# Toeplitz rows staged by one load for four blocks, and x in eight slots for its first 16 blocks

**Trace summary.** How to read it: one execution, slowest core, us unless ns; L and a number is a source line. 1 busy time by engine, 2 the same in 40 slices (tenths; PEclk the granted TensorE clock), 3 DMA queues, 4 the chain that set the end, 5 groups by cost and what they waited for, 6 DMA issues and landing times.

```text
span 1171.0 us, 16169 instructions
## 1 busy us (share of the span) xinstructions
PE 1156.6 (99%) x6000; PEld 964.9 (82%) x6000; DVE 693.5 (59%) x1110; ACT 566.9 (48%) x836; POOL 351.9 (30%) x202
## 2 busy tenths in 40 slices
PE   8999999999999999999999999999999999999997
PEld 8899999975888888888888888888888888888886
DVE  6667776666555556556555655555556555555553
ACT  3555666575445354445354545445353545454431
POOL 4300005023133333333333333333333333333330
PEclk9999999999999999999999999999999999999999
DMA  9998787612022222222222222222222222222202
GB/s 280 301 308 276 254 258 244 215 37 81 1 72 95 89 85 90 72 72 72 72 72 72 72 72 72 72 86 92 86 89 77 72 72 72 72 72 72 72 36 72
DMA packets 73762, 130.13 MB, mean 111 GB/s; under 512 B 3904, under 2 KB 32064, under 8 KB 73728
## 3 DMA queue, kind: packets, MB, share of 16 engines
q1 hardware_dynamic: 73728, 129.65, 34.8%
HBM read 96.08 MB, written 33.55 MB: 111 GB/s over the span
## 4 chain that ended last, share of the span: by engine, by line
PE 95%; DVE 2%; DMA 2%; issue 0%; POOL 0%; ACT 0%; POOLq 0%; SPq 0%; DVEq 0%
PE bank L867 10%; PE bank L875 10%; PE bank L876 10%; PE bank L861 10%; PE bank L879 10%; PE bank L860 10%; PE bank L776 8%; PE bank L915 5%; PE bank L793 5%; PE bank L836 3%; PE bank L842 3%; PE bank L850 2%; PE bank L851 2%; PE bank L811 2%; PE bank L808 2%; PE bank L809 2%
## 5 line engine op out<-in xcount | busy, mean ns | idle before, releaser
L409 POOL TENSOR_TENSOR x_lo<-x_f,x_hi 128x512 fp32r<-128x512 f32 x128 | 161.8, 1294 | 588.3 <-ACT x_hi L504 588.3
L531 ACT ACTIVATE h_f<-z_f 128x512 f32<-128x512 f32 x128 | 80.9, 632 | 296.9 <-DVE z_f L717 296.9
L875 PE MATMUL bank<-wh_hi,hT_hi 128*128 128x512 f32 x512 | 200.8, 392 | 0.0
L876 PE MATMUL bank<-wh_lo,hT_hi 128*128 128x512 f32 x512 | 199.9, 390 | 0.0
L861 PE MATMUL bank<-wx_lo,x_hi 128*128 128x512 f32 x512 | 199.7, 390 | 0.0
L860 PE MATMUL bank<-wx_hi,x_hi 128*128 128x512 f32 x512 | 199.6, 390 | 0.0
L726 DVE TENSOR_TENSOR hT_lo<-bank,hT_hi 128x512 fp32r<-128x512 f32 x128 | 88.6, 692 | 186.7 <-ACT hT_hi L535 186.7
L717 DVE TENSOR_TENSOR z_f<-bank,b_rows 128x512 f32<-128x512 f32 x128 | 88.6, 692 | 132.3 <-PE bank L879 129.2
L403 POOL TENSOR_TENSOR x_lo<-x_f,x_hi 128x2048 fp32r<-128x2048 f32 x32 | 147.8, 4617 | 1.2 <-PE bank L776 1.1
L867 PE MATMUL bank<-wx_hi,x_lo 128*128 128x512 f32 x512 | 144.8, 404 | 0.4 <-POOL x_lo L409 0.4
L776 PE MATMUL bank<-ring 128*128 128x128 f32 x1024 | 136.0, 277 | 4.6 <-DMA ring<-x_rev 3.2
(11 more groups left out here) (90 smaller groups left out, 1631.8 us busy)
## 6 DMA issues: line engine op xcount, KB each, us to landing
ring<-x_rev SPq DMA_DIRECT2D x64, 512.0 KB, 5.1
x_f<-x_dtb SPq DMA_DIRECT2D x32, 1024.0 KB, 8.3
out<-x_f SPq DMA_DIRECT2D x31, 1024.0 KB, 5.6
ring<-hankel SPq DMA_DIRECT2D x44, 512.0 KB, 4.0
ring<-hankel SPq DMA_DIRECT2D x20, 128.0 KB, 4.8
wx_f<-Wx SPq DMA_DIRECT2D x1, 1024.0 KB, 8.4
wh_f<-Wh SPq DMA_DIRECT2D x1, 1024.0 KB, 8.5
out<-x_f SPq DMA_DIRECT2D x4, 256.0 KB, 2.2
```

Source lines behind the costliest of these rows:

```text
L409: nc.gpsimd.tensor_tensor(x1_lo[:, c], x1_f[par][:, c], f(x1_hi[:, c]), ALU.subtract)\
L531: nc.scalar.activation(h_f[:], z_f[:], ACT.Tanh).then_inc(h_ready, 1)
L875: nc.tensor.matmul(z, hT_hi[:, k], wh_hi[:, k], start=False, stop=False)
L876: nc.tensor.matmul(z, hT_hi[:, k], wh_lo[:, k], start=False, stop=False)
```

**Starting point.**

- median time: 1171.95 us
- profiled execution, its own time: 1172.83 us
- its span: 1171.0 us
- granted TensorE clock: 0.999
- PE busy: 1156.6 us (99%)
- VectorE, ScalarE, GpSimd busy: 59%, 48%, 30%
- chain that ended last: PE, DVE, DMA: 95%, 2%, 2%
- first stage, 0 to 42 us: convolution of blocks 0 to 15

**Computes.**

```python
B, T, D, N = 128, 128, 512, 64
# layer 0: a causal convolution of length 128 over time, one filter per channel, then a gated scan
conv = conv_b + sum(x_pad[:, k:k + T, :] * cond[k, :] for k in range(128))   # x_pad: 127 zeros ahead
proj = conv @ Wp + bp                       # [B, T, 2N]
B_t, C_t = softplus(proj[..., :N]), tanh(proj[..., N:])
u = x @ Ws + bs
state_t = decay * state_(t-1) + dt * B_t * u_t
x = x + (C_t * state_t) @ Wo + bo
# layer 1: a plain recurrence
h_t = tanh(h_(t-1) @ Wh + x_t @ Wx + b)     # h_0 = cond
out = x + h
```

**Change tried.** The last-quarter rows of four blocks now lie side by side in a DRAM array of their own (`low_rows`) and are loaded at once into 128 partitions of a staging tile with two rooms (the first four blocks by a load each, into their quarter). All four quarters of the Toeplitz tile, the last one too, are written from there: GpSimd writes the fourth (1024 elements a partition), VectorE the third (768), ScalarE the second and first (512 and 256). x of blocks 0 to 15 goes round in eight slots, later blocks in four. x of block 0 comes in two halves. VectorE's start is in another order, and the first output product and its sums and copies in the last stage come one bank later.

```diff
+WIDE = 8
+WIDE_BLOCKS = 16
+            t_low = sb(early, "t_low", [P, 2, CH * P])
+            x_early = sb(early, "x_early", [P, WIDE - RING, CH * P])
...
+        def x_slot(n):
+            return n % WIDE if n < WIDE_BLOCKS else n % RING
+        def x_freed_by(n):
+            return n - WIDE if n < WIDE_BLOCKS + RING else n - RING
...
         def shift_from(n, q):
-            return t_part(n % RING)[quarter(n, 3), :, 0:(q + 1) * Q]
+            low = t_low[:, n // 4 % 2].rearrange("p (j l i) -> p j l i", j=CH // 2, i=2)
+            return low[quarter(n % 4), :, 0:(q + 1) * Q]
...
             def load_ring(n, slot):
-                if n < SHIFTED:
-                    sp.dma_start(t_rows[quarter(n, 3)], toeplitz_low(n)).then_inc(t_loaded[slot], DMA)
-                else:
+                if n < 4:
+                    sp.dma_start(low_room(0)[quarter(n)], low_rows[quarter(n)]).then_inc(first_low[n], DMA)
+                if n % 4 == 2 and n // 4 + 1 < SHIFTED // 4:
+                    k = n // 4 + 1
+                    if k > 1:
+                        sp.wait_ge(shifted_pool, 4 * (k - 1))   # and shifted_dve, shifted_act
+                    sp.dma_start(low_room(k), low_rows[k * P:(k + 1) * P]).then_inc(lows_loaded[k], DMA)
+                if n >= SHIFTED:
                     sp.dma_start(t_rows, toeplitz(n)).then_inc(t_loaded[slot], DMA)
-                sp.dma_start(x_part(slot), x_rev[:, bass.ds(n * CH, CH), :]).then_inc(x_part_loaded[slot], DMA)
-            for n in range(RING):
-                load_ring(n, n)
+                for half in (range(2) if n == 0 else range(1)):
+                    some = CH // 2 if n == 0 else CH
+                    sp.dma_start(x_part(n)[:, half * some:(half + 1) * some], x_rev[:, bass.ds(n * CH + half * some, some), :])\
+                      .then_inc(x_part_loaded[x_slot(n)] if half == 0 else second_half, DMA)
+            for n in range(WIDE):
+                load_ring(n, n % RING)
...
-            for n in range(RING, D // CH):
-                sp.wait_ge(conv_done, CH // PER_BANK * (n - RING + 1))
+            for n in range(WIDE, D // CH):
+                sp.wait_ge(conv_done, CH // PER_BANK * (x_freed_by(n) + 1))
...
@@ gpsimd, scalar and vector: each shift(n) @@
-                pool.wait_ge(t_loaded[slot], DMA * (n // RING + 1))
-                nc.gpsimd.tensor_copy(shift_to(n, 2), shift_from(n, 2)).then_inc(shifted_pool, 1)
+                pool.wait_ge(first_low[n] if n < 4 else lows_loaded[n // 4], DMA)
+                if n >= RING:
+                    pool.wait_ge(conv_done, CH // PER_BANK * (n - RING + 1))
+                nc.gpsimd.tensor_copy(shift_to(n, 3), shift_from(n, 3)).then_inc(shifted_pool, 1)
...
+                nc.scalar.copy(shift_to(n, 1), shift_from(n, 1))
                 nc.scalar.copy(shift_to(n, 0), shift_from(n, 0)).then_inc(shifted_act, 1)
...
-                nc.vector.tensor_copy(shift_to(n, 1), shift_from(n, 1)).then_inc(shifted_dve, 1)
+                nc.vector.tensor_copy(shift_to(n, 2), shift_from(n, 2)).then_inc(shifted_dve, 1)
             zero(0)
+            shift(0)
             zero(1)
-            shift(0)
+            shift(1)
             zero(2)
-            shift(1)
             zero(3)
...
@@ last stage @@
-                if m in (20, 21, 24, 25):
-                    x1_copy(0, 0, ((20, 21, 24, 25).index(m),))
+                if m in (21, 22, 25, 26):
+                    x1_copy(0, 0, ((21, 22, 25, 26).index(m),))
-                if m in (17, 18, 21, 22):
-                    x1_sum(0, 0, ((17, 18, 21, 22).index(m),))
+                if m in (18, 19, 22, 23):
+                    x1_sum(0, 0, ((18, 19, 22, 23).index(m),))
-                if m == 17:
+                if m == 18:
                     wo_product(0, FIRST_XB, range(0, 2))
-                if m == 21:
+                if m == 22:
                     pe.wait_ge(x1_ready, 2)
                     wo_product(0, FIRST_XB, range(2, KC))
```

More of the change, by code:

```diff
@@ L41, in wait, with build @@
         engine.wait_ge(sem, value)
-def build(nc, x_rev, x_dtb, hankel, h0_t, vectors, Wp, Ws, Wo, Wx, Wh, b, out):
+def build(nc, x_rev, x_dtb, hankel, low_rows, h0_t, vectors, Wp, Ws, Wo, Wx, Wh, b, out):
     ctx = ExitStack()
@@ L89, in build @@
         hT_hi = sb(ctx, "hT_hi", [P, KC, BATCH], F32R)
+        with ExitStack() as early:
+            t_low = sb(early, "t_low", [P, 2, CH * P])
+            x_early = sb(early, "x_early", [P, WIDE - RING, CH * P])
         with ExitStack() as unsplit:
@@ L151, in t_part, with x_loads, x_part @@
             return ring[:, slot, 0].rearrange("p (j l i) -> p j l i", j=CH // 2, i=2)
-        def x_part(slot):
-            return ring[:, slot, 1].rearrange("p (d b) -> p d b", d=CH)
+        def x_slot(n):
+            return n % WIDE if n < WIDE_BLOCKS else n % RING
+        def x_loads(n):
+            return n // WIDE + 1 if n < WIDE_BLOCKS else WIDE_BLOCKS // WIDE + (n - WIDE_BLOCKS) // RING + 1
+        def x_freed_by(n):
+            return n - WIDE if n < WIDE_BLOCKS + RING else n - RING
+        def x_part(n):
+            slot = x_slot(n)
+            return (ring[:, slot, 1] if slot < RING else x_early[:, slot - RING]).rearrange("p (d b) -> p d b", d=CH)
         def conv_room(c, m):
@@ L185, in build @@
         t_loaded = [sem(f"t_loaded{i}") for i in range(RING)]
-        x_part_loaded = [sem(f"x_part_loaded{i}") for i in range(RING)]
+        x_part_loaded = [sem(f"x_part_loaded{i}") for i in range(WIDE)]
+        lows_loaded = [sem(f"lows_loaded{i}") for i in range(SHIFTED // 4)]
+        first_low = [sem(f"first_low{i}") for i in range(4)]
+        second_half = sem("second_half")
         t_zeroed = sem("t_zeroed")
@@ L258, in toeplitz, with low_room, quarter @@
             return bass.AP(hankel.tensor, n * (CH // 2 * 4 * P), [[2, P], [4 * P, CH // 2], [1, 2 * TIME]])
[L260 to L267, removed]
+        def low_room(k):
+            return t_low[:, k % 2]
+        def quarter(q):
+            return slice(Q * q, Q * (q + 1))
         def shift_to(n, q):
-            return t_part(n % RING)[quarter(n, q), :, (3 - q) * Q:P]
+            return t_part(n % RING)[quarter(q), :, (3 - q) * Q:P]
         def shift_from(n, q):
-            return t_part(n % RING)[quarter(n, 3), :, 0:(q + 1) * Q]
+            low = t_low[:, n // 4 % 2].rearrange("p (j l i) -> p j l i", j=CH // 2, i=2)
+            return low[quarter(n % 4), :, 0:(q + 1) * Q]
         block = ctx.enter_context(nc.Block())
@@ L281, in load_ring @@
                 t_rows = ring[:, slot, 0].rearrange("p (j k) -> p j k", j=CH // 2)
-                if n < SHIFTED:
-                    sp.dma_start(t_rows[quarter(n, 3)], toeplitz_low(n)).then_inc(t_loaded[slot], DMA)
-                else:
-                    sp.dma_start(t_rows, toeplitz(n)).then_inc(t_loaded[slot], DMA)
-                sp.dma_start(x_part(slot), x_rev[:, bass.ds(n * CH, CH), :]).then_inc(x_part_loaded[slot], DMA)
-            for n in range(RING):
-                load_ring(n, n)
+                if n < 4:
[4 more added lines that the diff above has]
+                        sp.wait_ge(shifted_pool, 4 * (k - 1))
+                        sp.wait_ge(shifted_dve, 4 * (k - 1))
+                        sp.wait_ge(shifted_act, 4 * (k - 1))
+                    sp.dma_start(low_room(k), low_rows[k * P:(k + 1) * P]).then_inc(lows_loaded[k], DMA)
+                if n >= SHIFTED:
+                    sp.dma_start(t_rows, toeplitz(n)).then_inc(t_loaded[slot], DMA)
+                for half in (range(2) if n == 0 else range(1)):
[4 more added lines that the diff above has]
+                load_ring(n, n % RING)
                 if n == 1:
@@ L344, in shift @@
             def shift(n):
-                slot = n % RING
                 if n < RING:
@@ L430, in shift @@
             def shift(n):
-                slot = n % RING
                 if n < RING:
                     act.wait_ge(t_zeroed, n + 1)
-                act.wait_ge(t_loaded[slot], DMA * (n // RING + 1))
+                act.wait_ge(first_low[n] if n < 4 else lows_loaded[n // 4], DMA)
+                if n >= RING:
+                    act.wait_ge(conv_done, CH // PER_BANK * (n - RING + 1))
+                nc.scalar.copy(shift_to(n, 1), shift_from(n, 1))
                 nc.scalar.copy(shift_to(n, 0), shift_from(n, 0)).then_inc(shifted_act, 1)
@@ L557, in zero @@
             def zero(slot):
-                nc.vector.memset(t_part(slot)[quarter(slot, 0), :, 0:3 * Q], 0.0)
-                nc.vector.memset(t_part(slot)[quarter(slot, 1), :, 0:2 * Q], 0.0)
-                nc.vector.memset(t_part(slot)[quarter(slot, 2), :, 0:Q], 0.0).then_inc(t_zeroed, 1)
+                nc.vector.memset(t_part(slot)[quarter(0), :, 0:3 * Q], 0.0)
+                nc.vector.memset(t_part(slot)[quarter(1), :, 0:2 * Q], 0.0)
+                nc.vector.memset(t_part(slot)[quarter(2), :, 0:Q], 0.0).then_inc(t_zeroed, 1)
             def shift(n):
```

(34 more changed lines are left out.)

**Forecast.** TensorE was taken to bound the kernel almost everywhere, full DMA engines the first convolution stage. Terms of 3.8 - 0.3 + 1.0 = 4.5 us, 4.2 trusted, gave 1167.8 us, between 1166.2 and 1170.8.

**Outcome.** New time over old: 0.9965, so close to no change.

| | before | after |
|---|---|---|
| median time | 1172.42 us (8 runs, 1171.51 to 1174.18) | 1168.61 us (8 runs, 1167.59 to 1170.74) |
| ratio | | 0.9965, interval 0.9957 to 0.9974 |
| profiled execution, its own time | 1172.83 us | 1169.48 us |
| its span | 1171.0 us | 1167.7 us |
| granted TensorE clock | 0.999 | 0.997 |

A forecast was written before the change was run, and what follows sets the result against it.

The forecast's parts named there:

- the DMA engines' full rate bounds blocks 7 to 15: First convolution stage: nine blocks take 21.58 us, waiting for x at 297 GB/s; TensorE's pace gives 16.3, so 5.2 us winnable.
- the rate rises, to 320 GB/s: First stage: Toeplitz rows of four blocks in one load over 128 partitions raise the full DMA rate from 291 to 320 GB/s.
- the start of block 16 at 38.5 us: First stage, DMA bound: some 11.5 MB must land before block 16, 36 us from about 2.5.
- TensorE's 37.9: First stage, TensorE's own bound: block 2 starts at 12.5, then fourteen blocks of 1.815 us end at 37.9.
- x may run eight blocks ahead: First convolution stage: x may run eight blocks ahead, named beside the wide Toeplitz load with no size of its own.
- block 2 would start at 12.5 us instead of 11.5: Start of the first stage: ScalarE's two shifts, about 1.0 us together, and more VectorE work delay block 2 from 11.50.
- fourteen blocks of 1.815 us follow it: First stage: from block 2's start at 12.5, fourteen blocks run at 1.815 us each and end at 37.9.
- block 16 started 1.91 us earlier and not 3.8: End of the first stage: block 16 was to start near 38.6 instead of 42.42, 3.8 us earlier.
- ScalarE's longer shifts of blocks 17 to 19 cost 0.3 us: Convolution behind block 16: ScalarE's longer shifts of blocks 17 to 19 give back some 0.3 us.
- one more bank of work ahead of the first output product of the last stage: Last stage: one more turn and projection fills most of the 1.46 us wait for VectorE, saving 1.0 us.
- 4.2 predicted: Whole kernel: the part trusted of the 4.5 us summed gain, 4.2 us.
- The strongest way to a slower kernel: First stage: x itself holds transfers, rate falls to 265 GB/s, block 16 3.6 us late, 1174.6 us; chance of slower 0.06.

**Why the prediction was right, and where its steps were off.**

The prediction was 1167.8 us with a range of 1166.2 to 1170.8, and 1168.6 was measured. The convolution runs in 64 blocks of eight channels; the first stage is blocks 0 to 15. The main cause of the gain: from block 7 on in this stage the DMA engines were full and held TensorE to 2.40 us a block. With the Toeplitz rows of four blocks in one load over 128 partitions they move 356 instead of 294 GB/s between 20 and 36 us, and TensorE goes at its own 1.81 us a block. With those rows put back into one load of 32 partitions for each block, and all else of the change kept, the rate is 295 GB/s and the kernel takes 1.0006 of the time before (0.9997 to 1.0016), against 0.9965 with the whole change. The mechanism was the forecast one, but the closeness of the total is in part luck: the rate rose more than forecast, and a late start and a slower clock took back more.

- That the DMA engines' full rate bounds blocks 7 to 15, and 5.2 us can be won there: right. Between the starts of block 4 and block 16 the changed kernel takes 21.76 us, 5.5 us less than before.
- That the rate rises, to 320 GB/s, because the rows go over 128 partitions: right in its direction, and too careful. It was 356 to 361 at a share of 0.96 to 0.97. With that the DMA engines, which were to set the start of block 16 at 38.5 us, ahead of TensorE's 37.9, were no longer the limit: TensorE waited for no x after block 1, and its own path set 40.51. Whether the width of the loads or their number raised the rate is not separated, as the rows put back block by block were also four times as many loads. The Trainium skill, "SBUF — State Buffer", section "Door 1: The DMA port swizzle", says that DMA bandwidth depends on how many of SBUF's 16 ports the partitions reach, and its table puts partitions 0 to 31 on 8 of them; the fall from 426 GB/s with x alone to 320 once loads into 32 partitions alternate with it agrees in its direction, though no run here shows the ports themselves.
- That x may run eight blocks ahead was named beside it without a price. It is a condition: with four slots and the wide load the ratio was 1.0001, as the DMA engines then stood still from 16 to 18 us, two blocks waited 0.9 and 2.0 us for an x that was issued behind a load of 512 kB, and the clock fell once more behind the second wait. With eight slots but the old narrow loads it was 1.0022. Neither half alone made the kernel faster. With four slots a part of that is the clock: two of ten runs kept it up, at a mean of 0.999 and 1.000, and took 1170.76 and 1171.51 us against 1173.47 before.
- That block 2 would start at 12.5 us instead of 11.5: mis-sized. It started at 13.54. The step took the longer shifts into account and left out VectorE's new order, in which its waits of 0.53 and 1.23 us for rows stand ahead of the zeroing of the last slots and of the rates, and so of ScalarE's copy that frees the bank for block 2. With the old order put back alone block 2 started at 12.68, close to the 12.5 of the forecast: the order is worth 0.86 us, and most of the other 1.18 is the longer shifts (VectorE's of block 1 took 1.26 us instead of 0.42 there, and ScalarE has a copy of 0.61 us more). The load of 512 kB ahead of x of block 2 cost at most some 0.2 us there. The ratio with the old order, 0.9957 (0.9941 to 0.9974), is not told apart from 0.9965.
- That fourteen blocks of 1.815 us follow it: missed for two of them in the profiled execution. After gaps of 0.83 and 2.91 us TensorE had half its clock for a while, 1.2 instead of 2.4 GHz, and blocks 2 and 3 took 5.21 instead of 3.63 us. All eight runs of the changed kernel have a mean granted clock of 0.997 or 0.998, as the profiled one has, so they most likely paid this too. In the kernel whose last stage alone was put back, the clock stayed at 1.00 after a gap of 3.09 us, and seven of its eight runs have 0.999; why is open. The Trainium skill, "TensorE: Matmul & The Clock Gate", section "What's actually happening", says that the window over which activity is judged runs free of the kernel, so that the moment of a change depends on where a kernel falls in it; that the clock fell in one trace and not in another agrees with this, though no run here shows the window to be the reason. Filling the gap with ten matmuls kept the clock up, at a mean of 0.999 in four of five runs, but left the ratio at 0.9965 (0.9951 to 0.998), an interval too wide to show 1.2 us; in its trace 0.4 us of that was left at the end.
- So block 16 started 1.91 us earlier and not 3.8: 2.04 us for the late block 2 and 1.59 us for the clock were taken off 5.5.
- That ScalarE's longer shifts of blocks 17 to 19 cost 0.3 us: no such cost shows. The gain grew from 1.82 us at the end of block 16 to 2.13 at the end of block 19, and it is 2.13 at the end of block 61.
- That one more bank of work ahead of the first output product of the last stage is worth 1.0 us: right in the traces. It is 1.13 us between the two profiles, and 1.12 against the kernel with that part alone put back; in the times that kernel has a ratio of 0.9971 (0.996 to 0.9982), 0.7 us more, with intervals that overlap.

The sum of the profiles is 2.13 + 1.13 = 3.26 us, against 4.2 predicted and 3.8 between the medians. The strongest way to a slower kernel, that x itself holds the rate, is refuted: x alone went at 426 GB/s from 13 to 15 us in the kernel with eight slots and the old loads.

**What to carry to other kernels.**

When the DMA engines are full, look at how many partitions each load covers before counting bytes: loading 20% of the bytes in small loads into 32 partitions took 17% of the rate (294 against 356 GB/s) from all of them, with 1 kB and with 4 kB packets alike; merging them changed their number too, so width and number are one lever here. Staging several of them in one wide load paid here only with enough buffers behind it, since the large load goes ahead of others in the queue. Put no wait for a transfer ahead of an engine's start-up work that others need: two such waits moved the start of block 2 by 0.86 us in the traces. And look at the mean granted clock of every run before comparing times: one fall of the clock cost 1.6 us, about two fifths of what this change won.

**What the runs showed of the hardware that was not expected.**

- With almost only loads of x (512 kB, 128 partitions, 4 kB packets) the DMA engines moved 413 GB/s over 4 us, and 426 over the 2 us with x alone, where the mix before was full at 294.
- A gap of TensorE does not decide by itself whether its clock falls: after gaps of 1.04 and 1.85 us it was 0.50 in one window of 2 us, after 0.97 and 3.09 us it stayed at 1.00.
- The mean granted clock of a run goes with the number of such falls: 0.999 in the traces with none, 0.997 or 0.998 with one, 0.996 with two. So the falls can be counted in runs that have no trace.
